# Two adaptive-norm transformer layers: routing weights of the experts spread by DMA, down products behind the up products by two or five units

**Profile.** The page is one execution under the profiler, slowest core; times in us unless marked ns, Lnnn a source line. Parts: engine busy times, 40 slices in busy tenths (PEclk is TensorE's granted clock), DMA queues, the critical chain, the costliest instruction groups (busy, mean ns, idle before and its releaser), DMA issues. The chain is left out here.

```text
span 1267.2 us, 15693 instructions
## 1 busy us (share of the span) xinstructions
PE 1189.3 (94%) x5614; PEld 815.6 (64%) x5614; DVE 848.2 (67%) x1239; ACT 580.1 (46%) x791; POOL 230.2 (18%) x214
## 2 busy tenths in 40 slices
PE   7869999999999999889999899999999778999997
PEld 7635545545454554468888587878888546777775
DVE  5577777777777774464555675665657486777776
ACT  2406666666666667442222364553544152333332
POOL 2400101011010100133445000000000043444441
PEclk9859999999999999989999999999999998999999
DMA  3000000000000000121110000000000110111100
GB/s 127 1 0 1 1 1 1 1 1 1 1 1 1 1 1 1 56 71 33 43 50 12 17 18 13 4 12 0 4 1 1 31 34 26 41 41 41 41 33 34
DMA packets 20258, 25.22 MB, mean 20 GB/s; under 512 B 6128, under 2 KB 13040, under 8 KB 20208
## 3 DMA queue, kind: packets, MB, share of 16 engines
q1 hardware_dynamic: 20208, 24.56, 6.2%
HBM read 23.51 MB, written 1.05 MB: 19 GB/s over the span
## 5 line engine op out<-in xcount | busy, mean ns | idle before, releaser
L715 DVE TENSOR_REDUCE ac_mxp<-ps 128x2 f32<-128x1024 f32 (+1 forms) x337 | 316.5, 964 | 94.9 <-PE ps L605 94.8
L699 ACT ACTIVATE ac_p<-ps 128x1024 f32<-128x1024 f32 x256 | 248.4, 1022 | 118.0 <-PE ps L614 117.7
L605 PE MATMUL ps<-a_kk,ac_qa 128*128 128x512 f32 x512 | 196.9, 446 | 19.6 <-DVE ac_mxp L715 19.0
L1190 ACT ACTIVATE e_hh<-e_hf 128x512 fp32r<-128x512 f32 x102 | 64.5, 632 | 239.9 <-DVE e_hf L1224 128.8
L605 PEld LDWEIGHTS ps<-a_kk,ac_qa 128*128 128x128 f32 x512 | 93.0, 199 | 123.2 <-DVE ac_mxp L715 96.7
L614 PE MATMUL ps<-ac_qb,a_kk 128*128 128x512 f32 x512 | 161.6, 399 | 0.2 <-ACT ac_qb L674 0.2
L628 PE MATMUL ps<-ac_p,a_vall 128*32 128x512 f32 x1024 | 136.0, 604 | 0.0
L1230 DVE TENSOR_TENSOR e_hl<-e_hf,e_hh 128x512 fp32r<-128x512 f32 x96 | 79.9, 832 | 75.6 <-ACT e_hh L1190 75.6
L614 PEld LDWEIGHTS ps<-ac_qb,a_kk 128*128 128x128 f32 x512 | 95.3, 189 | 28.0 <-ACT ac_p L699 9.0
L315 PE MATMUL ps<-h_hi,e_wh 128*128 128x512 f32 x272 | 107.8, 396 | 0.0
L315 PE MATMUL ps<-h_lo,e_wh 128*128 128x512 f32 x272 | 107.4, 395 | 0.0
(11 more groups left out here) (270 smaller groups left out, 1942.5 us busy)
## 6 DMA issues: line engine op xcount, KB each, us to landing
e_raw<-in_experts SPq DMA_DIRECT2D x34, 256.0 KB, 2.5
e_raw<-in_experts SPq DMA_DIRECT2D x17, 384.0 KB, 2.9
mo_w<-in_wmod SPq DMA_DIRECT2D x2, 1536.0 KB, 8.4
x_tok<-in_x SPq DMA_DIRECT2D x2, 512.0 KB, 4.2
out_x<-s_o SPq DMA_DIRECT2D x2, 512.0 KB, 3.2
ap_rk<-in_rep_k SPq DMA_DIRECT2D x1, 512.0 KB, 8.8
b_wraw<-in_wq SPq DMA_DIRECT2D x4, 128.0 KB, 2.2
b_wraw<-in_wk SPq DMA_DIRECT2D x4, 128.0 KB, 2.3
```

Of the source, the lines that this page charges most:

```text
L605: last = nc.tensor.matmul(ps[:, bank + i, :], qa[:, u % 2, j * P:(j + 1) * P], kk[g % 2][:, h, half * HALF:(half + 1) * HALF], start=True, ...
L699: nc.scalar.activation(probs[:, step % SLOTS, h:h + 2, :], ps[:, bank:bank + 2, :], ACT.Exp, scale=SCALE).then_inc(score_free, 1)
L715: nc.vector.tensor_reduce(flat[:, p:p + size], ps[:, bank:bank + size, :], AX.X, ALU.max)\
L1190: nc.scalar.activation(hh[:, half, :], hf[:, half, :], ACT.Copy).then_inc(hh_done, 1)
```

**Timings so far.**

| | us |
|---|---|
| time, median of 3 (lowest to highest) | 1267.66 (1265.45 to 1269.1) |
| profiled execution: its own time / span of its profile | 1269.01 / 1267.2 |
| TensorE matmuls busy | 1189.3 (94%) |
| VectorE busy | 848.2 (67%) |
| ScalarE busy | 580.1 (46%) |
| GpSimd busy | 230.2 (18%) |
| 96 products that spread routing weights (line 1140) | 38.5 |

**Computes.**

```python
# layer 0
biased = sigmoid(x @ gate_weight.T) + expert_bias
# two of four groups by their two best; four experts among them
w = scores[sel]; w = w / w.sum(-1) * 2.5
for g, u, d, we in experts:
    acc += we[:, None] * ((silu(x @ g.T) * (x @ u.T)) @ d.T)
out = acc + shared_expert(x)
# layer 1: eight groups, four kept, six of 64 experts
h = relu(einsum('th,eih->tei', x, w1)) ** 2 * w_dense[:, :, None]
out = einsum('tei,ehi->th', h, w2) + shared
x = x + gb * out
```

**Change tried.** The transposed weights are copied to SBUF, written to a DRAM scratch, and for each routed unit read back with the row of its expert repeated over all partitions (64 each for the two experts of a pair), into one of four buffers. The products with `pick` are gone. In layer 1 VectorE multiplied the ReLU first with the weight and then with the ReLU again; now ScalarE squares it, and VectorE multiplies once, with the spread weight. The down products of a unit come two units (layer 0) or five units (layer 1) behind its up products; the inner results wait in 4 or 8 slots, as the split weights do, and the parts of the down products' input in rings of four. The transposition stands behind unit 1 (layer 0) or 4 (layer 1); the filler is gone. Splits of 2 and 4 units, before 1 and 2, are done in the norm's stage. In the choice the mask is applied by a minimum, the weights are not split into parts, and the zeroing of their tile is gone.

```diff
@@ Router.choose
-        order.mark(nc.vector.memset(cw[:].bitcast(mybir.dt.uint32), 0))
...
-        order.link(ts(gfill[:], gmask[:], BIG, -BIG, ALU.mult, ALU.add))
+        order.link(ts(gfill[:], gmask[:], 2.0, -1.0, ALU.mult, ALU.add))
+        order.link(ts(gfill[:], gfill[:], BIG, None, ALU.mult))
...
-        order.link(tt(m4, b, gmask[:].rearrange("p j g -> p (j g)").unsqueeze(2).to_broadcast(wide), ALU.mult))
-        order.link(tt(m4, m4, gfill[:].rearrange("p j g -> p (j g)").unsqueeze(2).to_broadcast(wide), ALU.add))
+        order.link(tt(m4, b, gfill[:].rearrange("p j g -> p (j g)").unsqueeze(2).to_broadcast(wide), ALU.min))
...
-        order.link(tt(masked[:], masked[:], winv[:].unsqueeze(2).to_broadcast([P, NJ, E]), ALU.mult))
-        order.link(nc.vector.tensor_copy(cw[:, :, 0:E], masked[:]))
-        order.link(tt(cw[:, :, 64:64 + E], masked[:], cw[:, :, 0:E].bitcast(F32), ALU.subtract))
-        nc.vector.tensor_copy(winv[:], wsum[:]).then_inc(self.cw_ready, 1)
+        tt(cw[:], masked[:], winv[:].unsqueeze(2).to_broadcast([P, NJ, E]), ALU.mult).then_inc(self.cw_ready, 1)
@@ experts: SyncE
+        cw_dram = nc.dram_tensor(n + "cwd", (E, T), F32).ap()
...
+            else:
+                for k in range(2):
+                    sp.dma_start(cwb[k * 64:(k + 1) * 64, slot].rearrange("p h n -> p (h n)"),
+                                 cw_dram[c * 2 + (k - 2 * NP)].unsqueeze(0).to_broadcast([64, T])).then_inc(cw_in[slot], 16)
...
+            for half in range(NH):
+                cols = slice(half * HALF, (half + 1) * HALF)
+                sp.wait_ge(router.ready, half + 1)
+                sp.dma_start(cw_dram[:, cols], router.cwT[:, cols]).then_inc(cw_out, 16)
+            sp.wait_ge(cw_out, 16 * NH)
+            for e in range(PRE - 1, STATIC):
+                load_weights(sp, e - (LAG - 1), 0, e - (LAG - 1))
...
@@ experts: TensorE
-                    nc.tensor.matmul(chip.ps[:, pick_bank(half), :], pick[par][:], cwT[:, cols],
-                                     start=True, stop=True).then_inc(pick_mm, 1)
...
-                    up(e, par, half, plain)
-                    if not first(e):
-                        down(e - 1, (par - 1) % WSLOTS, half, False)
+                    up(e, pos, half)
+                    if pos - LAG >= NP:
+                        down(e - LAG, pos - LAG, half)
...
+            for e in range(STATIC):
+                body(e, 0, e)
+                if 1 <= e <= NP:
+                    for half in range(2):
+                        down(e - 1, e - 1, half)
+                if e == NP and mod:
+                    mod.products(pe, router.BANK + 1)
+                if e == exp.turn_after:
+                    if mod:
+                        pe.wait_ge(mod.kept, 1)
+                    router.turn(pe)
+            exp.looped_units(pe, body)
@@ experts: VectorE
+            def body(e, i, pos, ups):
+                d, dpos = e - (LAG - 1), pos - (LAG - 1)
+                for half in range(2):
+                    times_cw(d, i, dpos, half)
+                    if gated and ups:
+                        times_up(e, pos, half)
+                for half in range(2):
+                    low(d, dpos, half)
```

More of the change, by code:

```diff
@@ L127, in products, with keep, columns @@
         last.then_inc(self.mm_done, 1)
-    def columns(self, dve, bank):
+    def keep(self, act, bank):
+        act.wait_ge(self.mm_done, 1)
+        self.nc.scalar.activation(self.raw[:], self.chip.ps[:, bank, 0:6 * NC], ACT.Copy).then_inc(self.kept, 1)
+    def columns(self, dve, source, done):
         nc, tmp = self.nc, self.tmp
         order = Order(dve, self.order_sem)
-        dve.wait_ge(self.mm_done, 1)
-        order.link(nc.vector.tensor_copy(self.mod[:], self.chip.ps[:, bank, 0:6 * NC]))
+        dve.wait_ge(done, 1)
+        order.link(nc.vector.tensor_copy(self.mod[:], source))
         by_kind = self.mod[:].rearrange("p (w c) -> p w c", c=NC)
@@ L973, in keep, with __init__ @@
             self.nc.vector.tensor_copy(self.cwT[:, half * HALF:(half + 1) * HALF],
-                                       self.chip.ps[:, self.BANK + half, :]).then_inc(self.ready, 1)
+                                       self.chip.ps[0:self.E, self.BANK + half, :]).then_inc(self.ready, 1)
 class Experts:
     loaded = False
-    SLOTS = 3
-    def __init__(self, nc, chip, ctx, tag, source, gated, n_plain, e2):
-        self.nc, self.source, self.gated, self.n_plain, self.e2 = nc, source, gated, n_plain, e2
+    RAWS, CWS = 2, 4
+    def __init__(self, nc, chip, ctx, tag, source, gated, n_plain, n_experts, slots, lag, looped, early, turn_after):
+        self.nc, self.source, self.gated, self.n_plain, self.n_experts = nc, source, gated, n_plain, n_experts
         self.n_units = source.shape[0]
+        self.slots, self.lag, self.early, self.turn_after = slots, lag, early, turn_after
+        self.ahead = n_plain + lag
+        self.static = self.n_units - looped * slots
+        self.loops = looped
         self.ups = 2 if gated else 1
@@ L1014, in units @@
[L1014 to L1020, removed]
-        sp.dma_start(self.raw[slot][:], self.source[e]).then_inc(self.w_in[slot], 16)
[L1023 to L1042, removed]
@@ new lines, in __init__, with place @@
+        self.raw = [chip.sb(f"{n}raw{i}", [P, wall], ctx=ctx) for i in range(self.RAWS)]
+        self.w_hi = [chip.sb(f"{n}wh{i}", [P, wall], F32R, ctx) for i in range(slots)]
+        self.w_lo = [chip.sb(f"{n}wl{i}", [P, wall], F32R, ctx) for i in range(slots)]
+        self.zero = chip.sb(n + "zero", [P, 1], ctx=ctx)
+        self.w_in = [chip.sem(f"{n}win{i}") for i in range(self.RAWS)]
+        self.w_split, self.down_mm, self.order_sem = (chip.sem(n + s) for s in ("ws", "dm", "po"))
+    def place(self, i, pos, ring, back=0):
+        return (pos - back) % ring, i * (self.slots // ring) + (pos - back) // ring
@@ new lines, in looped_units, with load_unit, split_unit @@
+    def looped_units(self, eng, body):
+        with eng.Fori(0, self.loops) as i:
+            for u in range(self.slots):
+                body(i * self.slots + (self.static + u), i, self.static + u)
+    def load_unit(self, sp, e, i, pos):
+        slot, _ = self.place(i, pos, self.RAWS)
+        if pos >= self.RAWS:
+            sp.wait_ge(self.w_split, e - (self.RAWS - 1))
+        sp.dma_start(self.raw[slot][:], self.source[e]).then_inc(self.w_in[slot], 16)
+    def split_unit(self, pool, order, e, i, pos):
+        nc = self.nc
+        raw_slot, round_ = self.place(i, pos, self.RAWS)
+        slot, _ = self.place(i, pos, self.slots)
+        raw, w_hi, w_lo = self.raw[raw_slot], self.w_hi[slot], self.w_lo[slot]
+        order.done = e + 1
+        if pos >= self.slots:
+            pool.wait_ge(self.down_mm, e * 2 - (2 * self.slots - 2))
+        pool.wait_ge(self.w_in[raw_slot], round_ * 16 + 16)
+        order.link(nc.gpsimd.tensor_tensor(w_hi[:], raw[:], self.zero[:].to_broadcast(list(raw.shape)), ALU.add))
@@ L1043, in split_unit @@
         nc.gpsimd.tensor_tensor(w_lo[:], raw[:], w_hi[:].bitcast(F32), ALU.subtract).then_inc(self.w_split, 1)
-        pool.wait_ge(self.w_split, e + 1)
     def load(self, sp):
-        sp.dma_start(self.e2_t[:], self.e2).then_inc(self.e2_in, 16)
-        self.first_units(lambda e, slot, before, plain: self.load_unit(sp, e, slot, before))
+        for e in range(self.early + self.RAWS):
+            self.load_unit(sp, e, 0, e)
     def split(self, pool):
@@ L1052, in split @@
         order.link(self.nc.gpsimd.memset(self.zero[:], 0.0))
-        pool.wait_ge(self.e2_in, 16)
-        for e in range(self.n_plain):
-            self.split_unit(pool, order, e, e, 0, True)
+        for e in range(self.early):
+            self.split_unit(pool, order, e, 0, e)
 def experts(nc, chip, tag, exp, layer, router, mod=None):
-    NP, cwT = exp.n_plain, router.cwT
-    gated, n_units, UPS, WUP, WSLOTS, units = exp.gated, exp.n_units, exp.ups, exp.wup, exp.SLOTS, exp.units
-    w_hi, w_lo, pick, w_split, down_mm = exp.w_hi, exp.w_lo, exp.pick, exp.w_split, exp.down_mm
+    NP, LAG, S, PRE, STATIC, CWS = exp.n_plain, exp.lag, exp.slots, exp.ahead, exp.static, exp.CWS
+    gated, n_units, UPS, WUP = exp.gated, exp.n_units, exp.ups, exp.wup
+    w_hi, w_lo, w_split, down_mm, E = exp.w_hi, exp.w_lo, exp.w_split, exp.down_mm, exp.n_experts
+    RINGS = 4
     n = f"e{tag}_"
@@ L1069, in experts @@
         a = chip.sb(n + "a", [P, 2, HALF], ctx=ctx)
[L1070 to L1075, removed]
-        block = ctx.enter_context(nc.Block())
-        def first(e):
-            return isinstance(e, int) and e == 0
+        t = chip.sb(n + "t", [P, S, 2, HALF], ctx=ctx)
@@ new lines, in experts @@
+        cwb = chip.sb(n + "cwb", [P, CWS, 2, HALF], ctx=ctx)
+        hf = chip.sb(n + "hf", [P, RINGS, HALF], ctx=ctx)
+        hh = chip.sb(n + "hh", [P, RINGS, HALF], F32R, ctx)
+        hl = chip.sb(n + "hl", [P, RINGS, HALF], F32R, ctx)
```

(195 more changed lines are left out.)

73 lines of the change are left out of this document (17 added, 56 removed).

**Forecast.** VectorE was taken to pace layer 1's experts and TensorE layer 0's; layer 1 should become bound by TensorE. 22 + 7 + 8 - 1 = 36 us less gives 1231 us, 8 times in 10 between 1219 and 1246.

**Outcome.** The kernel now needs 2.7% less time.

The kernel after takes 1230.95 us (median of 4, 1228.85 to 1240.66) against 1266.61 us (median of 4, 1265.45 to 1269.1) before: ratio 0.9731, 95% interval 0.9677 to 0.9785, or 35.7 us less. The profiled execution took 1228.85 us, with a span of 1227.1 us.

A forecast was written before the change was run, and what follows sets the result against it.

The forecast's parts named there:

- VectorE paced layer 1: Layer 1's experts before: VectorE's chain, 5.5 us a unit plus split delays, makes products take 0.242 us against layer 0's 0.232.
- The steady gain of 22 us: Layer 1's routed units become bound by TensorE at 5.6 us, 0.72 less each, about 22 us over 30 units.
- Layer 0, 7 us: Layer 0's experts: two products fewer in each of 16 units at 0.232 us, saving 7 us.
- The opening, 8 us: Layer 1's opening: up products of five units replace filler and idling; 5 us of waits for 13, 8 us gained.
- The norms, 1 us: Norm stages: the splits done earlier may cost 1 us there.
- The rival: Layer 1: 512 KB per unit from DRAM arrives late, each unit 1.5 us longer, about 1285 us; slower given 0.04.

**Why the time came out as it was predicted, and the term that was mis-sized.**

The time fell from 1266.61 to 1230.95 us, by 35.7 us, where 36 had been predicted. The main mechanisms were the predicted ones; that the total came within 1 us is luck, as a cost that was put some 4 us too low cancelled gains that were put too low. The main cause is that layer 1's expert units are no longer paced by VectorE. Taking the spreading products and one of two VectorE multiplies out of the kernel before, and leaving all else as it was, gave 1235.73 us; layer 1's experts fell from 233.8 to 209.9 us, and a unit from 6.3 to 5.6 us.

- **VectorE paced layer 1.** The prediction read this from two numbers: a product every 0.242 us in layer 1 against 0.232 us in layer 0, and a chain per half of two multiplies, a wait of 0.70 us for ScalarE's copy and a subtraction. The trace and the runs bear it out. In 190 us of layer 1 in the kernel before, VectorE was busy 146.5 us and waited 41.9 us for that copy, 60 times, which leaves it next to nothing. Without the 64 spreading products of layer 1 its experts took 234.0 us, nothing less than before, with 15.7 us of new waits for that chain. With one multiply less per half and all products kept they took 223.8 us, at 0.231 us a product. TensorE was shown busy for 189.2 of 190 us while VectorE set its pace, and for 140.0 of 140 us when it set the pace itself. The Trainium skill (Perfetto Trace Analysis, "Identifying the Most-Contended Engine") says that the busy share of matmuls is not a good measure of how close a kernel is to its roofline, as they are pipelined; these two numbers agree. It is the count of products in a stretch that tells the two cases apart.
- **The steady gain of 22 us.** 30 units at 0.72 us less each were predicted; with the two removals alone layer 1's experts lost 23.9 us. Layer 1 has 32 routed units, and 32 x 0.72 = 23 us. The prediction gave the lag a share in this, as VectorE could subtract while the other half is copied. No run shows such a share: with the two removals and a lag of one unit the products already start every 0.231 us, and in the kernel after they do so with a lag of two units as with five.
- **Layer 0, 7 us.** Two products per unit at full pace, 32 x 0.232. With the products alone removed, layer 0's experts fell from 166.1 to 159.2 us; with the whole change to 157.3 us in one profile and to 160.7 us in another, of a kernel whose layer 0 is the same.
- **The opening, 8 us.** Filler and wait of 13 us were to shrink to waits of 5 us; they shrank to 3.05 and 2.77 us. Layer 1's experts are 10.3 us shorter than in the kernel with the two removals alone (199.7 against 209.9 us). The clock, which the prediction left out, covers the 2 us beyond the forecast: in the kernel with the two removals the granted clock was 0.50 behind the wait of 6.90 us, so that eight transposes took 1.97 us and the next twelve products came 0.43 us apart; behind the wait of 3.05 us it was 1.00, 1.06 us and 0.23 us. The choice itself came no sooner: from its first operation to its last it took 22.8 us, before 22.7. So the gain is the up products that stand in its time. Most of the 10.3 us is the lag's part: with two units of lag instead of five layer 1's experts took 208.6 us and the kernel 1239.96 us, as the choice and the weights' way through DRAM were no longer covered.
- **The norms, 1 us: the term that was mis-sized.** The splits that were moved into the norm stages were to cost 1 us there; about 5 us is what they cost over all profiles. In the profile of the kernel after, the two norms with their routers are 3.7 and 3.5 us longer than before. In layer 0 the norm's chain of tiny VectorE operations lies on the path, and three of them ended with the split beside them: 1.36, 1.65 and 1.39 us in place of 0.17. TensorE waited 5.42 us for it instead of 2.66, and at a granted clock of 0.50 its next 16 transposes took 3.67 us instead of 2.00. In layer 1 the chain was no slower than before. There VectorE's subtractions met the splits and took 2.37 and 2.47 us for two, in place of 1.29 and 1.37; TensorE waited 3.81 us for the end of that stage instead of 1.86, and the router's first eight products came 0.43 us apart. With the extra splits put back into the experts' stage, the chain in layer 0 is back at 0.17 us an operation, the subtractions in layer 1 at 1.29 us for two, and the experts take no more time for it. The kernel took 1227.19 us with them put back, which fits, though its interval overlaps that of 1230.95 us.
- **The rival did not come.** Reading 512 KB per unit from DRAM might have been late in every unit of layer 1. TensorE waited 2.77 us for the first unit's weights and for no later one in the steady part: the products kept on while DMA moved 240 GB/s at 1054 to 1062 us, and in the steady part they keep their 0.231 us with DMA at 147 GB/s and a share of 0.53. The 1285 us that were put to this rival do not follow from its own figures: 32 units at 1.5 us more than before are 48 us, and less the 14 us of the other terms that gives about 1301 us.

So the sum holds with other shares: some 24 us from the steady units of layer 1, 5 to 9 us from layer 0, 10 us from the opening, less about 5 us in the norms. That makes 34 to 38 us beside the 35.7 measured; what is left over is less than the 5.6 us by which the untouched attention varies between profiles.

**What to carry to other kernels.**

Count how many products start in a stretch before calling TensorE the bound; if the pace differs between two stages with equal products, take work off the engine that the slower one waits for, and only then does taking products away pay. Running ahead of a late result is worth what it covers at the opening and here it was worth nothing in the steady part, where a lag of two units gave the same pace as five. Work moved into an earlier stage is free only if it does not hold up that stage's path: here the early splits cost about 5 us in the norms, and without them the experts were no slower.

**What the runs showed of the hardware that was not expected.**

- A VectorE operation on eight columns waited for a whole GpSimd operation beside it, 1.36 us in place of 0.17. In the Trainium skill (SBUF — State Buffer, "Who interferes with whom") a VectorE instruction with two SBUF inputs contends with a GpSimd instruction that reads SBUF, and the order of issue decides which of two blocks. The trace agrees for the three operations shown, which read two SBUF tensors (two buffers of one name stand as one in the rows): each began after a split that reads SBUF and ended when it ended.
- An operation with a single SBUF input was held too: the chain's `tensor_scalar` began 0.21 us after a split in the norm of layer 1 and took 0.90 us, until the split's end. That section counts `tensor_scalar` among those that can take both ports. The same operation took 0.17 us in the norm of layer 0, where it began 0.02 us ahead of a split.
- Some waits of a few us cost more than their length. Behind 3.81 us without products in the norm ahead of layer 1's experts, the granted clock was 0.54 in the next 3.7 us, close to the lower level of 1.2 GHz; behind 6.8 us at the opening with a lag of two it was 0.50. The half-clock products cost about 1.5 us each time. Behind the waits of 3.05 and 2.77 us at the opening of the kernel after it was 1.00.
